# Three mixes of the expert answers planned within the first maxima of the second cross-attention

**Profiler page.** How to read it: one execution, slowest core, us unless ns; L and a number is a source line. 1 busy time by engine, 2 the same in 40 slices (tenths; PEclk the granted TensorE clock), 3 DMA queues, 4 the chain that set the end, 5 groups by cost and what they waited for, 6 DMA issues and landing times.

```text
span 3837.7 us, 44056 instructions
## 1 busy us (share of the span) xinstructions
PE 3483.5 (91%) x18248; PEld 1467.6 (38%) x18248; DVE 1990.9 (52%) x3277; ACT 1442.7 (38%) x1645; POOL 997.4 (26%) x481
## 2 busy tenths in 40 slices
PE   7999999989999899998764959889999999999987
PEld 3444443434434344343223722234323422342252
DVE  4445455454654545545340056655655566656444
ACT  3334344433444334433231204433444244434513
POOL 3556445354453544545200030000000000000000
PEclk9999999999999999998776969989999999999987
DMA  3000000000000000000004410100100100010000
GB/s 144 12 12 29 12 12 6 12 34 12 12 6 12 34 12 12 6 8 13 22 9 133 135 58 18 54 23 29 28 18 23 34 23 18 23 34 23 1 17 6
DMA packets 65934, 108.28 MB, mean 28 GB/s; under 512 B 4589, under 2 KB 49285, under 8 KB 65222
## 3 DMA queue, kind: packets, MB, share of 16 engines
q1 hardware_dynamic: 62662, 97.08, 8.0%
q0 software_dynamic: 3072, 8.39, 0.7%
HBM read 88.68 MB, written 16.78 MB: 27 GB/s over the span
## 4 chain that ended last, share of the span: by engine, by line
PE 84%; DVE 7%; ACT 4%; another core or an unknown queue 2%; POOL 2%; issue 1%; DMA 1%; DVEq 0%; ACTq 0%; SPq 0%; POOLq 0%
PE ring L1189 12%; PE pv L1082 10%; PE ring L1071 9%; PE pv L1210 9%; PE ring L1150 4%; PE ring L1182 3%; PE ring L1052 3%; PE ring L1195 3%; PE ring L1068 3%; PE ring L1029 2%; PE ring L1043 2%; PE ring L1044 2%; PE ring L1030 2%; PE ring L1268 2%; PE ring L1097 2%
## 5 line engine op out<-in xcount | busy, mean ns | idle before, releaser
L1452 POOL TENSOR_TENSOR wide<-wide 124x1024 f32<-124x1024 f32 (+1 forms) x352 | 828.2, 2353 | 267.4 <-ACT wide L1351 253.7
L1358 ACT ACTIVATE wide<-ring 124x1024 f32<-124x1024 f32 (+2 forms) x544 | 530.0, 1023 | 634.5 <-PE ring L1189 629.6
L1587 DVE CUSTOM_DVE_ANT_0 slim<-ring,slim 128x802 bf16<-128x802 f32 x512 | 508.5, 993 | 267.6 <-PE ring L1150 235.0
L1351 ACT ACTIVATE wide<-ring 124x1024 f32<-124x1024 f32 (+1 forms) x416 | 426.0, 1026 | 582.9 <-PE ring L1071 547.0
L1571 DVE TENSOR_REDUCE max_a<-ring 128x2 f32<-128x802 f32 x512 | 508.0, 995 | 242.4 <-PE ring L1052 241.9
L1082 PE MATMUL pv<-wide 124*64 124x512 f32 (+1 forms) x1664 | 453.1, 624 | 25.6 <-ACT wide L1351 25.6
L1071 PE MATMUL ring<-wide 64*124 64x512 f32 (+1 forms) x1664 | 428.9, 594 | 0.0
L1189 PE MATMUL ring<-slim 32*128 32x512 f32 x2176 | 402.8, 672 | 12.0 <-DVE slim L1612 7.1
L1597 DVE TENSOR_REDUCE slim<-ring 128x2 f32<-128x1024 f32 x256 | 309.4, 1223 | 186.2 <-PE ring L1162 183.1
L1466 POOL CAST slim<-slim 128x1601 bf16<-128x1601 f32 x16 | 24.4, 1523 | 1295.6 <-DMA slim<-in_ctx_k 999.4
L1150 PE MATMUL ring<-slim 32*128 32x401 bf16 x1024 | 230.6, 358 | 22.3 <-DVE max_b L1587 12.3
(11 more groups left out here) (233 smaller groups left out, 4079.0 us busy)
## 6 DMA issues: line engine op xcount, KB each, us to landing
slim<-in_ctx_k SPq DMA_DIRECT2D x16, 800.5 KB, 4.3
wide<-in_w_pair SPq DMA_DIRECT2D x32, 384.0 KB, 3.1
slim<-in_ctx_v SPq DMA_DIRECT2D x16, 744.0 KB
wide<-in_w SPq DMA_DIRECT2D x16, 512.0 KB, 5.1
wide<-in_we SPq DMA_DIRECT2D x16, 512.0 KB, 3.5
wide<-in_ctxT SPq DMA_DIRECT2D x4, 1601.0 KB, 7.3
wide<-padded_x SPq DMA_DIRECT2D x8, 640.0 KB, 7.2
expert_rows<-wide SPq DMA_DIRECT2D x8, 640.0 KB, 3.8
```

Source lines behind the costliest of these rows:

```text
L1351: sc.activation(exps_a[0:kn, slot_of[unit], :], slot[0:kn, :], ACT.Exp, scale=WIDE ** -0.5).then_inc(scalar_done, 1)
L1358: sc.activation((exps_2 if blk == 2 else exps_34)[0:kn, first + 2 * i:first + 2 * i + 2, :].rearrange("p h n -> p (h n)"), ring_t[0:kn, ba ...
L1452: po.tensor_tensor(sums[0:kn, :], sums[0:kn, :], view, ALU.add).then_inc(pool_done, 1)
L1587: ve.tensor_tensor_reduce(out=max_junk.rearrange("p (j n) -> p j n", j=2), in0=two[:, :, 0:CHUNK], in1=maskQ_sb[:, q, c0:c0 + 2 * CHUNK].r ...
```

**Starting point.**

| | before |
|---|---|
| median of 3 executions | 3838.81 us (3838.32 to 3839.64) |
| the profiled execution | 3839.64 us, span 3837.7 us |
| mean granted TensorE clock | 0.93 |
| TensorE (PE) busy | 3483.5 us, 91% |
| VectorE (DVE) busy | 1990.9 us, 52% |
| ScalarE (ACT) busy | 1442.7 us, 38% |
| GpSimd (POOL) busy | 997.4 us, 26% |
| chain that ended last | PE 84%, DVE 7%, ACT 4% |

**Computes.**

```python
x = x + tanh(g_xattn[0]) * L0_xattn(layernorm(x), ctx)            # block 1: 16 heads of 64
x = x + tanh(g_ffn[0])   * L0_ffn(layernorm(x))                   # block 2, below
x = x + tanh(g_xattn[1]) * L1_xattn(ctx, ctx, layernorm(x), mask) # block 3: 16 heads of 16, masked
x = x + tanh(g_ffn[1])   * L1_ffn(layernorm(x))                   # block 4: attention + dense top-2 experts

def L0_ffn(x):                       # block 2
    src = rmsnorm(x + gqa(x), norm1_w)
    # top-2 of 8 experts with a capacity: rows scattered to slots, w1, gelu, w2, rows gathered back
    src = src + moe(src)             # moe: out_w = out_rep * w_topk; sum over the two choices
    return rmsnorm(src, norm2_w)

def L1_xattn(values, keys, queries, mask):   # block 3
    energy = where(mask == 0, -1e20, einsum("nqhd,nkhd->nhqk", q, k))
    attn = softmax(energy / sqrt(256), axis=3)
    return einsum("nhql,nlhd->nqhd", attn, v) @ w_out.T + b_out
```

**Patch.** The planner's step `mix` of batch b (b = 1, 2, 3) needed `rowb` of batch 0, group b - 1. It now needs the first maximum of query tile b of batch 0, group 0. Each `rms2` still needs its `mix`. The mix of batch 0, the instructions of all units and their waits on data are the same; the order of the units changes with the plan.

```diff
     def mixes():
         for b in range(B):
-            yield Step(use=(("ve", 4.2),), needs=(("rowb", 3, 0, b - 1),) if b else (), name=("mix", b), late=3.0)
+            yield Step(use=(("ve", 4.2),), needs=(("max3", 0, 0, b, 0, 0),) if b else (), name=("mix", b), late=3.0)
             emit(("mix", b))
             yield Step(use=(("ve", 6.5),), needs=(("mix", b),), name=("rms2", b), late=2.0)
             emit(("rms2", b))
```

**Estimate beforehand.** VectorE was taken to bound the third attention block's start, where TensorE awaits the first maxima. The sum was 3838.8 + 28.5 - 16 = 3851 us; predicted 3850 us, range 3837 to 3864 us.

**After the run.** New time over old: 1.0055, so slower.

| | before | after |
|---|---|---|
| median of 10 executions | 3838.57 us (3821.76 to 3848.18) | 3857.16 us (3846.57 to 3874.97) |
| ratio | | 1.0055, 95% interval 1.0034 to 1.0077 |
| span of the profiled execution | 3837.7 us | 3864.7 us |
| mean granted TensorE clock | 0.93 | 0.925 |

What follows compares the result with a forecast made beforehand.

Steps and rivals of the forecast that it cites:

- The step on the start: Start of the third attention block: three mix and norm pairs of 9.5 us each on VectorE's path, +28.5 us, TensorE idling.
- The step on what comes back: Three group ends of batch 0: VectorE's freed 9.5 us per group closes some 60% of each nearly 9 us gap, -16 us.
- The clock part: At each group end, TensorE's lowered granted clock (0.50 and 0.72) costs about 3 us more, counted within the gap.
- the idle part: At each group end, TensorE idles 3.9 + 1.9 us waiting for VectorE, counted within the gap of nearly 9 us.
- The rest: Remainder of the third attention block, whose order is woven anew: should change little; no size given.
- The strongest way to the other side: Three gaps close wholly (-27 us), the end between batches 0 and 1 gives 10 us: near 3830 us; faster 0.13.

**Why the prediction was right, and which of its terms were off.**

**The main cause.** The change puts three pairs of mix and RMS norm among the first 32 maxima of the third attention block, where VectorE works without a gap and TensorE has nothing else. The stretch from the first mix to the reduced maxima grew from 56.4 to 84.8 us, +28.4 us. With the pairs' work left out there, and the order kept, it took 57.4 us, and the kernel was 0.29% faster than before instead of 0.55% slower. That is the cause of the slowdown.

**The step on the start: right in kind, and in its sum.** The prediction took one pair at 9.5 us from the timeline (the one of batch 0) and said 3 x 9.5 = +28.5 us. TensorE's waits for the maxima grew by 28.4 us. That the two agree to 0.1 us is partly luck: the pairs added 9.1, 9.1 and 10.3 us, two a little less than the one that was read, and the third more, as an instruction of its norm took 1.59 us instead of 0.42 while GpSimd made a cast. VectorE did not start a maximum ahead of a mix that stood before it; the Trainium skill's page "PSUM — Partial Sum Buffer" says in its section "Engine vs sequencer instructions" that VectorE's queue is strictly first in, first out, and the trace agrees: the maxima resume at 2292.27 us, right behind the norm.

**The step on what comes back: the sign was right, the size and the reason not quite.** In the kernel before, each of the first three groups of heads ended with TensorE waiting for the next group's maxima. The prediction gave back 16 us, as 60% of three gaps of nearly 9 us, and said that VectorE's freed 9.5 us in each group would do it. Measured were 11.9 us. Two points were off:

- The reason. With the pairs moved and all else kept in the old order, the stretch from the first reduced maxima to the output came back by only 1.7 us (270.0 against 271.7 us), and the kernel was 0.82% slower. In that order the last two maxima of the next group and the tail of this one (its values copied, transposed and divided) stand behind the last values of the group, whatever VectorE has to do earlier. The other 10.2 us came with the new order, in which the planner, with no pair to place, wove the maxima nearer the group's start. With that new order and the pairs put back late the kernel was 0.56% slower than before, with 19.6 us of waits for maxima behind the pairs. So neither the freed engine nor the order alone gave the gain.
- The size. The gaps did not close by 60% each. TensorE's idle time fell from 6.3 to 1.0 us in group 0 and from 6.1 to 1.4 us in group 2, but only from 5.7 to 4.3 us in group 1, whose end kept a wait of 4.5 us where it had been 5.8. What held it open is the tail of group 1, which stands between the last maximum and the step that puts the reduced maxima into the operands of the next scores; with the tail moved behind that step, in one execution, the wait was 0.4 us and the group took 65.2 us instead of 69.3.

**The clock part of that term did not show.** Taken apart, the 16 us are 10.5 us of idle time (60% of three times 5.8) and 5.3 us of clock: the prediction counted about 3 us in each gap for the clock that had fallen (granted 0.50 and 0.72, that is at the lower of the two levels, 1.2 and 2.4 GHz, for part of the time). From the first maxima to the output TensorE was idle 22.1 us before and 10.5 after, so the idle part came in at 11.6 us. It was busy 249.9 us before and 249.5 us after, so the clock part came in at 0.4. The slow restarts at the ends of groups 0 and 2 had gone (granted clock 1.00 at the end of group 0), but the clock was low elsewhere: from 2341 to 2344 us, early in group 0, it was 0.53 with TensorE busy all 3.00 us. The run with the tail moved has the same matmuls there, behind the same pause of 0.6 us, and its clock was 1.00; over groups 0 and 2 it was granted 0.97 instead of 0.92, and from the first maxima to the output TensorE was busy 244.2 us. So TensorE's busy time differed by 5.3 us between two executions of nearly the same order, as much as the term is worth; whether fewer open ends pay it back, and why the clock fell in one of the two and not in the other, stays open. The Trainium skill's page "TensorE: Matmul & The Clock Gate" says in "What's actually happening" that the throttled level is the default and activity releases it; the trace agrees, for over the 85 us of the start, with TensorE busy only 29.5, the granted clock is 0.50.

**The rest.** The prediction said that the rest of the block, woven anew, would change little, and so it was: the last group of batch 0 took 76.4 us instead of 74.0 with TensorE idle 3.8 us instead of 4.1, and from just behind the output of block 3 for batch 0 the two plans are the same. The strongest way to the other side wanted all three gaps closed and a further 10 us from the end between batches 0 and 1; neither came.

**The sum.** Predicted was 3850 us, from +28.5 - 16 = +12.5. The two terms as measured in the profiled executions give +28.4 - 11.9 = +16.5 us, and the 4 us between come from the clock part. The timed ratio gives +21 us, with an interval of 13 to 30, so +16.5 lies within it. The profiled executions themselves are 27.0 us apart, of which 10.5 lie where the order is the same.

**What to carry to other kernels.**

Independent work of an engine is free only where that engine isn't what the others wait for; the price of moving it into a stretch where that engine runs without gaps was its whole duration here, and that can be read beforehand from two rows of the timeline (9.5 us read, 9.1 to 10.3 paid). When an order is planned by a model, a moved unit changes two things, when the engine is free and where everything else stands; keep the old order and move the unit alone to see which of the two counts. When stages of two orders are compared, count the matmuls between the boundaries first: a stage that is shorter may only hold less work, and the idle time tells more. To close a gap at a loop's end, look for what stands between the last piece of the next stage's preparation and its first use: here a tail of 3.4 us on VectorE.

**What the runs showed of the hardware that was not expected.**

- Stages with the same order differ between executions by half of the effect: in six profiled executions (before, after and the four experiments) the stage from the output of batch 0 to the end took 1266.4 to 1275.8 us, and the first 2240 us took 2234.1 to 2247.3 us.
- VectorE and GpSimd held each other up. The tail's division (128x256) took 0.42 to 0.43 us on VectorE wherever it was not begun under a GpSimd cast of 128x1601. In the 43 places in the six profiled executions where it was begun while such a cast ran, it took 0.46 to 1.77 us and ended 0.26 to 0.29 us after the cast, whenever it had started; so did the norm's instruction of 1.59 us, in all three runs that have it there. In the seven places where the division started with the cast or up to 0.16 us ahead of it, the cast took 1.65 to 1.81 us instead of 1.52. No run takes the casts away, so this rests on the times alone.
- In the loop each norm's square root makes ScalarE load a function table and load the exponential's again, 1.28 us each. The kernel before has 48 such loads, the changed one 42, as three norms moved out of the loop; ScalarE's busy time fell from 1442.7 to 1435.3 us, and no wait of TensorE shows that it mattered here.
